# A recommendation model's forward pass: six of 416 table gathers fetched row by row by SyncE

**Trace summary.** How to read it: one execution, slowest core, us unless ns; L and a number is a source line. 1 busy time by engine, 2 the same in 40 slices (tenths; PEclk the granted TensorE clock), 3 DMA queues, 4 the chain that set the end, 5 groups by cost and what they waited for, 6 DMA issues and landing times.

```text
span 754.1 us, 6098 instructions
## 1 busy us (share of the span) xinstructions
PE 353.1 (47%) x1744; PEld 301.2 (40%) x1744; DVE 204.3 (27%) x675; ACT 201.5 (27%) x637; POOL 394.4 (52%) x423
## 2 busy tenths in 40 slices
PE   2400075433753535435654247543275353543797
PEld 1400064322643524435543236443264352443675
DVE  6200022323132132231322312232313313223334
ACT  1010033212242133321322313321224203332354
POOL 5777444554655544666445565455465554466000
PEclk9955568666775657756577677766667665775688
DMA  3231111111111111111111111111111111111000
GB/s 82 42 72 26 18 16 18 27 20 26 24 17 28 27 16 18 23 29 26 16 16 26 21 30 19 16 26 19 24 23 17 26 27 16 18 23 29 7 0 15
DMA packets 19047, 18.23 MB, mean 24 GB/s; under 512 B 8535, under 2 KB 12345, under 8 KB 19020
## 3 DMA queue, kind: packets, MB, share of 16 engines
q0 software_dynamic: 13312, 13.66, 13.0%
q1 hardware_dynamic: 4532, 4.31, 1.8%
q10 hardware_dynamic: 1194, 0.16, 0.2%
HBM read 15.18 MB, written 2.10 MB: 23 GB/s over the span
## 4 chain that ended last, share of the span: by engine, by line
another core or an unknown queue 46%; PE 21%; ACT 20%; issue 10%; DVE 2%; DMA 0%; ACTq 0%
ACT gram L180 12%; PE gram_ps L497 9%; ACT embT L166 6%; PE mlp_ps L510 4%; PE mlp_ps L442 3%; PE mlp_ps L457 2%; PE rowsT_ps L481 2%; DVE gram L180 1%; DVE embT L166 1%; ACT h L390 1%; ACT h L383 1%; PE mlp_ps L504 1%; PE mlp_ps L450 0%; DMA x_sb<-in_r_dense_features_dram 0%
## 5 line engine op out<-in xcount | busy, mean ns | idle before, releaser
L243 POOL DMA_INDIRECT emb<-in_L_rec_tables_dram,row_idx x416 | 393.6, 946 | 301.0 <-DVE row_idx L309 178.9
L180 ACT COPY gram<-gram_ps 32x48 f32<-32x48 f32 (+1 forms) x512 | 122.5, 239 | 394.4 <-remote 268.4
L180 DVE COPY gram<-gram_ps 32x48 f32<-32x48 f32 (+1 forms) x512 | 121.4, 237 | 380.3 <-remote 244.0
L481 PE MATMUL rowsT_ps<-ident,emb 128*128 128x128 f32 (+1 forms) x224 | 41.3, 295 | 386.2 <-ACT embT L166 336.0
L481 PEld LDWEIGHTS rowsT_ps<-ident,emb 128*128 128x128 f32 (+1 forms) x224 | 27.2, 144 | 397.4 <-issue 391.2
L497 PEld LDWEIGHTS gram_ps<-embT 128*128 128x128 f32 x1024 | 165.3, 257 | 19.0 <-issue 17.9
L497 PE MATMUL gram_ps<-embT 128*128 128x100 f32 x1024 | 169.2, 341 | 5.4 <-DVE embT L166 4.9
L166 DVE COPY embT<-rowsT_ps 64x512 f32<-64x512 f32 (+2 forms) x96 | 62.9, 691 | 114.0 <-remote 76.4
L166 ACT COPY embT<-rowsT_ps 64x512 f32<-64x512 f32 x64 | 51.5, 874 | 96.8 <-remote 75.9
L510 PE MATMUL mlp_ps<-w_gram,gram 128*128 128x256 f32 x224 | 69.8, 472 | 2.0 <-ACT gram L180 2.0
L510 PEld LDWEIGHTS mlp_ps<-w_gram,gram 128*128 128x128 f32 x224 | 55.2, 249 | 13.7 <-DVE gram L180 2.3
(11 more groups left out here) (24 smaller groups left out, 35.1 us busy)
## 6 DMA issues: line engine op xcount, KB each, us to landing
emb<-in_L_rec_tables_dram,row_idx POOLq DMA_INDIRECT x416
out_dram<-out_sb SPq DMA_DIRECT2D x16, 128.0 KB, 1.7
w_gram<-w_tri SPq DMA_DIRECT2D x3, 192.0 KB
w_sb<-in_L_rec_W_dram SPq DMA_DIRECT2D x1, 512.0 KB
raw_idx<-n_r_sparse_features_dram SPq DMA_DIRECT2D x2, 182.0 KB
w_gram<-w_tri SPq DMA_DIRECT2D x1, 224.0 KB
x_sb<-in_r_dense_features_dram ACTq DMA_DIRECT2D x1, 104.0 KB, 3.0
w_sb<-in_L_rec_W_dram SPq DMA_DIRECT2D x1, 64.0 KB
```

What stands on the lines that cost most here:

```text
L180: last = copy(gram[FP * g:FP * (g + 1), q, t0:NS, c0 + a0 * SQ + s:c0 + a1 * SQ:SQ], gram_ps[FP * s:FP * (s + 1), a0:a1, src:src + SQ * (N ...
L243: nc.gpsimd.indirect_dma_start(emb[:, j, k, :], None, tables_v[:, :], bass.IndirectOffsetOnAxis(ap=row_idx[:, j, k:k + 1], axis=0),).then_ ...
L481: last = nc.tensor.transpose(rowsT_ps[BANK[c]][0:m * EMB, (k - 8 * BANK[c]) // 2, :, :], emb[:, j, k:k + m, :], ident[:, :])
```

**Starting point.**

| what | us |
|---|---|
| median of three runs (542.35 to 543.95) | 542.38 |
| profiled execution, its span | 754.1 |
| PE busy with matmuls, all | 353.1 |
| PE busy with weight loads, all | 301.2 |
| POOL busy, 416 gathers and little else | 394.4 |
| DVE busy | 204.3 |
| ACT busy | 201.5 |
| the 416 gathers: busy, mean of one | 393.6, 0.946 |

**Task.**

```python
x = jax.nn.relu(dense_features @ W0 + b0)
x = jax.nn.relu(x @ W1 + b1)
dense_out = jax.nn.relu(x @ W2 + b2)
emb = jax.vmap(lambda t, idx: t[idx], in_axes=(0, 1), out_axes=1)(tables, sparse_features)
gram = jnp.einsum('bid,bjd->bij', emb, emb)
interact = gram[:, TRIU_I, TRIU_J]
features = jnp.concatenate([dense_out, interact], axis=1)
return features @ Wt + bt
```

**Change tried.** SP fetches what six gathers fetched: the 13th gather (fields 24 and 25) of the first unit of rounds 2 to 7. DVE prepares the row offsets for it in `sp_off`, from indices that two more DMAs load. For each of the six, SP loads 8 times 16 offsets from SBUF into registers and issues 128 DMAs of one row (256 bytes) each into `by_hand`, then waits until all have landed. PE's `transposes` of that chunk reads `by_hand` instead of `emb` and waits for `by_hand_in`. The 16 output stores go from SP to ACT. `row_idx` now holds all units, so `later_idx`, `stage_idx` and the wait for it are gone. All loops over rounds are unrolled. After its last gather POOL issues seven more (`PROBES`, of 128 to 16 rows), whose rows nothing reads.

```diff
--- before.py
+++ after.py
@@ -58,6 +58,11 @@
...
+    R_SP = 2
+    N_SP = ROUNDS - R_SP
+    LOADED = 16
+    PROBES = [128, 127, 124, 120, 64, 32, 16]
@@ -68,6 +73,7 @@
...
     tables_v = tables.rearrange("f v e -> (f v) e")
+    tables_flat = tables.rearrange("f v e -> (f v e)")
@@ -87,8 +93,17 @@
...
-        later_idx = sb("later_idx", [P, NU, NK], u32)
-        row_idx = sb("row_idx", [P, UR, NK], u32)
+        by_hand = sb("by_hand", [P, N_SP, EMB])
+        sp_raw = sb("sp_raw", [N_SP, 2, US], i32)
+        sp_wrap = sb("sp_wrap", [N_SP, 2, US])
+        sp_capped = sb("sp_capped", [N_SP, 2, US])
+        sp_wrapped = sb("sp_wrapped", [N_SP, 2, US])
+        sp_row = sb("sp_row", [N_SP, 2, US])
+        sp_off = sb("sp_off", [N_SP, 2 * US], u32)
+        spare = sb("spare", [P, len(PROBES), EMB])
+        row_idx = sb("row_idx", [P, NU, NK], u32)
         emb = sb("emb", [P, UR, NK, EMB])
@@ -123,7 +138,11 @@
...
         later_ready = sem("later_ready")
-        idx_staged = sem("idx_staged")
+        sp_idx_in = sem("sp_idx_in")
+        sp_idx_step = sem("sp_idx_step")
+        sp_idx_ready = sem("sp_idx_ready")
+        by_hand_in = sem("by_hand_in")
+        spare_in = sem("spare_in")
         tri_zeroed = sem("tri_zeroed")
@@ -197,6 +216,10 @@
...
                     idx_in[1], 16)
+            with nc.allow_non_contiguous_dma(reason="one field's indices"):
+                for x in range(2):
+                    sp.dma_start(sp_raw[:, x, :], sparse_v[:, 0, R_SP * UR // 2:NP:UR // 2, F - 2 + x].rearrange(
+                        "s t -> t s")).then_inc(sp_idx_in, 16)
             sp.dma_start(w1_sb[:, :, :], w1.rearrange("(c p) n -> p c n", p=P)).then_inc(mlp_w_in, 16)
@@ -213,10 +236,18 @@
...
                              w_tri[:, col(t0, g) - 1:F - 1:SQ, :]).then_inc(w_top_in, 16)
-            with sp.Fori(0, ROUNDS) as r:
-                for q in range(2):
-                    sp.wait_ge(out_ready[q], r + 1)
-                    sp.dma_start(out_v[:, bass.ds(r * 2 + q, 1), :], out_sb[:, q:q + 1, :]).then_inc(stored[q], 16)
+            sp.wait_ge(sp_idx_ready, 1)
+            for i in range(N_SP):
+                for p0 in range(0, P, LOADED):
+                    _, offs = nc.values_load_multi_w_load_instructions(
+                        sp_off[i:i + 1, p0:p0 + LOADED], engines=[sp.engine], min_val=0,
+                        max_val=(F * VOCAB - 1) * EMB,
+                        skip_runtime_bounds_check_because="DVE has clamped the rows to their tables")
+                    for p, off in enumerate(offs, p0):
+                        sp.dma_start(by_hand[p:p + 1, i, :],
+                                     tables_flat[bass.ds(off, EMB)].rearrange("(a e) -> a e", a=1)
+                                     ).then_inc(by_hand_in, 16)
+                sp.wait_ge(by_hand_in, 16 * P * (i + 1))
             for q in range(2):
@@ -232,26 +263,34 @@
...
-            def gather(r, j):
+            def gather(r, j, chunks=range(len(CHUNKS))):
                 wait_if_any(pool, rowsT_in_psum[LAST], r * UR + j + 1 - UR)
-                wait_if_any(pool, idx_staged, r * UR + j + 1 - UR)
+                if r == 1 and j == 0:
+                    pool.wait_ge(later_ready, 1)
                 nc.gpsimd.nop(nofuse=True)
-                for c, ks in enumerate(CHUNKS):
-                    for k in ks:
+                for c in chunks:
+                    for k in CHUNKS[c]:
                         nc.gpsimd.indirect_dma_start(
                             emb[:, j, k, :], None, tables_v[:, :],
-                            bass.IndirectOffsetOnAxis(ap=row_idx[:, j, k:k + 1], axis=0),
+                            bass.IndirectOffsetOnAxis(ap=row_idx[:, r * UR + j, k:k + 1], axis=0),
                         ).then_inc(rows_in[j][c], 16)
             pool.wait_ge(idx_ready, 1)
-            for j in range(UR):
-                gather(0, j)
-            with pool.Fori(1, ROUNDS) as r:
+            for r in range(R_SP):
                 for j in range(UR):
                     gather(r, j)
+            for r in range(R_SP, ROUNDS):
+                gather(r, 0, range(LAST))
+                for j in range(1, UR):
+                    gather(r, j)
+            for i, n in enumerate(PROBES):
+                nc.gpsimd.indirect_dma_start(
+                    spare[0:n, i, :], None, tables_v[:, :],
+                    bass.IndirectOffsetOnAxis(ap=row_idx[0:n, 0, 0:1], axis=0),
+                ).then_inc(spare_in, 16)
@@ -278,7 +317,7 @@
...
                     dve.wait_ge(base_ready, 2)
-                dst = row_idx[:, :, :] if part == 0 else later_idx[:, 0:NU - UR, :]
+                dst = row_idx[:, u0:u1, :]
                 nc.vector.scalar_tensor_tensor(
@@ -287,13 +326,27 @@
...
             nc.vector.memset(gram[:, :, 0, :], 0.0)
-            nc.vector.memset(later_idx[:, NU - UR:NU, :], 0)
             nc.vector.memset(h2[H2:H2 + 1, :], 1.0).then_inc(consts_set, 1)
...
+            dve.wait_ge(sp_idx_in, 32)
+            nc.vector.tensor_scalar(sp_wrap[:, :, :], sp_raw[:, :, :], 0.0, float(VOCAB), ALU.is_lt, ALU.mult)
+            nc.vector.tensor_scalar(sp_capped[:, :, :], sp_raw[:, :, :], float(VOCAB - 1), None, ALU.min).then_inc(
+                sp_idx_step, 1)
+            dve.wait_ge(sp_idx_step, 1)
+            nc.vector.tensor_tensor(sp_wrapped[:, :, :], sp_capped[:, :, :], sp_wrap[:, :, :], ALU.add).then_inc(
+                sp_idx_step, 1)
+            dve.wait_ge(sp_idx_step, 2)
+            for x in range(2):
+                last = nc.vector.tensor_scalar(sp_row[:, x, :], sp_wrapped[:, x, :], 0.0,
+                                               float((F - 2 + x) * VOCAB), ALU.max, ALU.add)
+            last.then_inc(sp_idx_step, 1)
+            dve.wait_ge(sp_idx_step, 3)
+            nc.vector.tensor_scalar(sp_off[:, :], sp_row[:, :, :].rearrange("i x s -> i (x s)"), float(EMB), None,
+                                    ALU.mult).then_inc(sp_idx_ready, 1)
             dve.wait_ge(consts_set, 1)
-            dve.wait_ge(later_ready, 1)
@@ -303,11 +356,6 @@
...
-            def stage_idx(r, j):
-                nc.vector.tensor_copy(row_idx[:, j:j + 1, :],
-                                      later_idx[:, bass.ds(r * UR + j, 1), :]).then_inc(idx_staged, 1)
@@ -326,7 +374,6 @@
...
                     embT_evac(r, j)
-                    stage_idx(r, j)
@@ -336,7 +383,7 @@
             vector_round(0, first=True)
-            with dve.Fori(1, ROUNDS) as r:
+            for r in range(1, ROUNDS):
                 vector_round(r)
@@ -396,10 +443,18 @@
...
-            def scalar_round(r):
+            def store(r, q):
+                act.wait_ge(out_ready[q], r + 1)
+                act.dma_start(out_v[:, bass.ds(r * 2 + q, 1), :], out_sb[:, q:q + 1, :]).then_inc(stored[q], 16)
+            def scalar_round(r, first=False):
                 embT_evac(r, 0)
+                if not first:
+                    store(r - 1, 0)
                 gram_blocks(r, 0)
                 embT_evac(r, 1)
+                if not first:
+                    store(r - 1, 1)
                 l0_evac(r)
@@ -410,9 +465,11 @@
...
-            scalar_round(0)
-            with act.Fori(1, ROUNDS) as r:
+            scalar_round(0, first=True)
+            for r in range(1, ROUNDS):
                 scalar_round(r)
+            store(ROUNDS - 1, 0)
+            store(ROUNDS - 1, 1)
@@ -458,12 +515,16 @@
...
-            def transposes(r, j, chunks=range(len(CHUNKS))):
+            def transposes(r, j, chunks=range(len(CHUNKS)), by_sp=False):
                 n = r * UR + j
...
-                    pe.wait_ge(rows_in[j][c], (r + 1) * (16 * len(ks)))
+                    own = by_sp and c == LAST
+                    if own:
+                        pe.wait_ge(by_hand_in, (r - (R_SP - 1)) * (16 * P))
+                    else:
+                        pe.wait_ge(rows_in[j][c], (r + 1) * (16 * len(ks)))
@@ -479,7 +540,8 @@
...
                         last = nc.tensor.transpose(rowsT_ps[BANK[c]][0:m * EMB, (k - 8 * BANK[c]) // 2, :, :],
-                                                   emb[:, j, k:k + m, :], ident[:, :])
+                                                   by_hand[:, bass.ds(r - R_SP, 1), :] if own else emb[:, j, k:k + m, :],
+                                                   ident[:, :])
                     last.then_inc(rowsT_in_psum[c], 1)
@@ -512,9 +574,9 @@
...
-            def tensor_round(r, first=False):
-                transposes(r, 0)
+            def tensor_round(r, first=False, by_sp=False):
+                transposes(r, 0, by_sp=by_sp)
                 if not first:
@@ -539,8 +601,10 @@
             tensor_round(0, first=True)
-            with pe.Fori(1, ROUNDS) as r:
+            for r in range(1, R_SP):
                 tensor_round(r)
+            for r in range(R_SP, ROUNDS):
+                tensor_round(r, by_sp=True)
             top(ROUNDS - 1, 1)
```

**Effect.** The kernel now needs 1.0% less time.

The changed kernel takes 537.70 us (median of four runs, 537.25 to 537.83), the kernel before 543.16 on the same chips; the ratio is 0.9895, with a 95% interval of 0.9878 to 0.9912. By that ratio it is 5.7 us less (4.8 to 6.6), where 7.5 were forecast; the rest of this text looks for the missing 1.8. Measured again beside other kernels the ratio is 0.9890 (0.9872 to 0.9909).

What follows compares the result with a forecast made beforehand. POOL's gather issue was taken as the bound: 525.6 plus 2.2 landing and 14.9 tail make 542.7 us. From the median 542.38, six gathers (7.50) come off, giving 534.9; range 533 to 552.

Steps and rivals of the forecast that it cites:

- The bound: On POOL: a timed run is 416 gathers issued without a stall plus a short tail, 542.7 us in sum.
- The 212 us: Profiled span of the kernel before beyond its timed runs: claimed to be added by recording, 212 us.
- Six gathers, 7.50 us: On POOL: six gathers leave at a pitch of 1.2505 us, 7.50 us straight off the path.
- The spares, hidden with 6 us over: At POOL's end: seven spare gathers land by 11.0 us, inside a tail of 17.1, so cost nothing.
- Rival 5: At POOL's end: the kernel waits for spares averaging over 2.1 us each; 538.4 us at 2.6; chance 0.04.
- SyncE's item: SP's 128 row DMAs, eight register loads and landing for one gather: 69.6 us, starting at 40.
- The edge at 73.4: On SP: the longest time an item may take before TensorE ends late, 73.4 us.
- The rule against the change: SP's row DMAs: 512 sequencer cycles, 0.43 us each, would give some 650 us; weighed, 0.25 us chosen.
- The figure beside rival 1: SP's register loads: some 200 ns a register, making a load 3.2 us and the time 584.
- rival 1: SP's register loads: 16 serial trips make SP late from 2.2 us a load; 589 us at 3.3; chance 0.09.
- The rest at nothing: Stores on ACT, index copy off DVE, index preparation, unrolling, contention from SP's DMAs: no effect on the time.

Runs made afterwards that it cites:

- b2_before_unrolled: The kernel before with all loops over rounds unrolled and nothing else: 544.39 us against 544.72, ratio 0.9995.
- s3_stream_unused: The changed kernel without spares, POOL issuing all 416 gathers, SP's 768 rows fetched but unread: 543.83 us against 543.90 before, ratio 0.9999.
- a2_full_spares: The changed kernel with seven spare gathers of 128 rows each instead of 128 to 16: 537.26 us, ratio to before 0.9856.
- b1_before_spares: The kernel before with the same seven spare gathers behind its last one, nothing else: 546.47 us against 544.72, ratio 1.0037.
- s4_seven_items: The changed kernel without spares, SP fetching seven gathers, from round 1 on: 539.75 us against 543.90 before, ratio 0.9914.
- a1_no_spares: The changed kernel without the seven spare gathers: 537.09 us against 544.72 before, ratio 0.9858.

**Why the prediction was right, point by point.**

The direction and the range (533 to 552) were right; the point, 534.9, was 2.8 us low, and just outside the forecast's own range (533 to 537). Of the 2.8, 0.8 come from its base: it started from 542.38, and the median of four runs is 543.16. The other 2.0 are in the gain (1.8 by the ratio).

- **The bound.** Right, and for a better reason than it had. The sum of POOL's issue without stalls gave 542.7; the undisturbed span of the kernel before is 542.7, with 416 gathers and no stall. That the two agree to the digit is luck: with the faster last product the span is 541.6 (b2_before_unrolled, equal in time). A small flaw: the metric is 1.8 to 2.2 us above the span in the twelve undisturbed profiled executions, and the forecast compared its sum, which is a span, with the time. It used only the difference of two such sums.
- **The 212 us.** Wrong in its cause. They were put down to recording, which would stretch SyncE most. Recording by itself stretches nothing of that size: the other twelve profiled spans are 532.7 to 544.4. The first execution profiled was disturbed, and the statement that the profiled span may grow where the time falls was wrong with it. What saved the forecast was the order of its reading: it sorted the waits by whether the timed runs had room for them.
- **Six gathers, 7.50 us.** Right: 7.7 without spares (ratio 0.9858, 6.7 to 8.8), with the pitch at 1.25 and nothing else in the change worth anything that the intervals can tell (s3_stream_unused 0.9999, b2_before_unrolled 0.9995).
- **The spares, hidden with 6 us over.** This is the step that failed, and it is the only one found that explains the missing gain (some 1 to 2 us of 2.0). Its three terms were all mis-sized. A gather of 127 rows takes 2.56 us, one of 124 takes 1.29, both priced at 0.95; with their pauses the seven took 10.6 us and not 8.8. What follows the last gather was taken for its landing, 2.2 us; it is the drain, 7.3. And from the last needed gather (517.3) to the output (533.2) are 15.9 us and not 17.1. So the 6.1 us of margin became 15.9 - 10.6 - 7.3 = -2.0. The price of the odd sizes was not in the trace of before. The drain was: it ends 7.5 us after the last gather there too (703.8 against 696.3), 50 us before the end, where it cost nothing and was not read. Rival 5 named the place (the end waits for the spares) with a wrong threshold, 2.1 us a gather. By the numbers above it is (15.9 - 7.3) / 7 = 1.2, and the mean was 1.5. So rival 5 is what happened, and it had 0.04.
- **SyncE's item.** 69.6 forecast, 63.4 measured. The row: 0.42 against 0.39, the DMA in it 228 ns where 245 was read from four of w_tri's, the single ALU step 33 ns against 37, the move 29 as read. The load: 1.7 against 1.23. The landing at the end of an item: 2.2 against about 1.3. These make 61.3; the other 2.1 us of an item are longer pauses between the instructions, which the forecast did not have. The start: 40 against 41.5. The edge at 73.4 holds roughly: 73.5 cost nothing in the ratio, and an item that came at 484.6, where 480.4 was the latest by the forecast, cost some 3 us.
- **The rule against the change.** The prediction weighed a figure of 512 sequencer cycles for each DMA (the Trainium skill, DMA: Bandwidth & Descriptors, Why a DMA increments its semaphore by 16 and not by 1), by its estimate 0.43 us and a time of some 650. The trace does not agree: the 768 row DMAs take 0.23 us, 0.30 at most.
- **The figure beside rival 1.** Some 0.2 us a register (the Trainium skill, Runtime: NRT & Kernel Launch, Instruction fetch mechanics); the skill speaks there of loads from HBM. The trace, with loads from SBUF, shows less: 16 values take 1.23 us, 0.077 each with all that is fixed. The measurement decides.
- **The rest at nothing.** Right as a whole: s3_stream_unused has the stores on ACT, the index copy off DVE and the stream beside the gathers, and its ratio is 0.9999. None of them was run by itself.

**What to carry to other kernels.**

Where one engine only issues, add up its issues without its stalls and compare the sum with the timed runs before any wait of the profile is believed; here the difference of two such sums (7.5 us) came within what the intervals can tell of the measured 7.7. Work that is moved to an idle queue won here what it took off the bound, as long as it met its deadlines. Measure its time per item and the time from the last use to the end, and the edge follows to some 2 or 3 us. Gathers at the end are not free because nobody reads their rows: the program also waits for POOL's drain, which came 5.4 to 8.1 us after its last indirect DMA. Look for it in the trace even where it ends early.

**What was not expected of the hardware.**

- POOL's drain ended 7.3 us after the end of the last gather both in the changed kernel and in a2_full_spares, whatever the sizes of the spares. It was not the same in all kernels: 5.4 us with 409 gathers, 6.8 with 410, 7.5 with 416, 7.3 with 417, 8.1 with the 423 of b1_before_spares. What sets it is open. The shortest, of s4_seven_items, with its last gather:

```profile
515.47 0.94 POOL L275 DMA_INDIRECT emb<-in_L_rec_tables_dram,row_idx  x1 [0.30 <-issue]
```

```profile
L79 POOLq DRAIN  x1: 20333/20333/20333, 501.5 to 501.5; - x1
```

- A gather of 127 rows kept POOL busy for 2.56 us and one of 124 for 1.29, where 128 took 0.94 and 120, 64 and 16 took 0.98, 0.94 and 0.86. The same in two kernels (the changed one and b1_before_spares). The second place in the row is not the reason, since a full gather there took 0.94 (a2_full_spares); what is, no run shows.
- TensorE's last product (14 matmuls) takes 3.26 us in some executions and 4.95 in others, by the granted clock. In the first it is 1.00, the level of 2.4 GHz, all the way; in the second its mean is 0.67, with matmuls at 1.2 GHz (634 ns each) among those at 2.4 GHz (379 ns each). The stretches of a1_no_spares, then of a2_full_spares (busy PE, PEld, DVE, ACT, POOL, then the granted clock, the DMA share and GB/s):

```profile
527.50:531.20 3.70, 3.26 (x14) 2.58 (x14) 0.28 (x2) 0.16 (x1) 0.00 (x0) 1.00 0.05 16
```

```profile
528.40:533.60 5.20, 4.95 (x14) 3.77 (x14) 0.12 (x1) 0.00 (x0) 0.00 (x0) 0.67 0.00 0
```

  These 1.7 us are as large as what the spares cost. Spans of two single executions are therefore no measure of 2 us here, unless the last product is equally fast in both; otherwise take the ratios.
